# Residuals of adjacency and weight tiles on GpSimd, rounding of weights on ScalarE, in a two-layer graph kernel

**Profile.** The page is one execution under the profiler, slowest core; times in us unless marked ns, Lnnn a source line. Parts: engine busy times, 40 slices in busy tenths (PEclk is TensorE's granted clock), DMA queues, the critical chain, the costliest instruction groups (busy, mean ns, idle before and its releaser), DMA issues.

```text
span 829.3 us, 14407 instructions
## 1 busy us (share of the span) xinstructions
PE 776.2 (94%) x4704; PEld 677.4 (82%) x4704; DVE 621.1 (75%) x1393; ACT 467.5 (56%) x945; POOL 158.9 (19%) x167
## 2 busy tenths in 40 slices
PE   5878999999999999999999999999999999999897
PEld 3667889787897878788897888978788797888786
DVE  5579777877777867868677877777778787775775
ACT  4256556565665655656565655656566566565331
POOL 2122301312031311304013130131202222020200
PEclk9699999999999999999999999999999999999999
DMA  6132112121210213102221121212111121200000
GB/s 215 58 114 83 51 52 78 51 77 51 91 54 32 76 51 126 51 0 76 101 76 51 51 76 51 76 51 76 51 53 73 51 76 52 70 8 1 26 26 25
DMA packets 35737, 51.97 MB, mean 63 GB/s; under 512 B 1664, under 2 KB 19328, under 8 KB 35712
## 3 DMA queue, kind: packets, MB, share of 16 engines
q1 hardware_dynamic: 35712, 51.65, 18.7%
HBM read 43.26 MB, written 8.39 MB: 62 GB/s over the span
## 4 chain that ended last, share of the span: by engine, by line
PE 75%; DVE 12%; issue 8%; ACT 3%; POOL 1%; DVEq 0%; POOLq 0%; DMA 0%; ACTq 0%; SPq 0%
PE bank_s L752 7%; PE bank_s L754 6%; PE bank_s L753 6%; PE bank_t L854 6%; PE agg L752 6%; PE agg L753 6%; PE agg L754 6%; PE att L752 6%; PE att L754 6%; PE att L753 6%; PE bank_t L752 5%; PE bank_t L753 4%; PE bank_t L754 4%; DVE h_hi L537 2%; DVE p_hi L686 2%
## 5 line engine op out<-in xcount | busy, mean ns | idle before, releaser
L752 PE MATMUL att<-v_hi,p_hi 128*128 128x258 f32 x512 | 155.3, 303 | 11.3 <-DVE p_lo L695 11.3
L434 ACT ACTIVATE a_t<-bank_t 128x512 f32<-128x512 f32 x128 | 76.4, 597 | 139.3 <-PE bank_t L854 125.7
L754 PE MATMUL att<-v_hi,p_lo 128*128 128x258 f32 x512 | 144.9, 283 | 0.0
L753 PE MATMUL att<-v_lo,p_hi 128*128 128x256 f32 x512 | 144.8, 283 | 0.0
L491 ACT ACTIVATE bank_s<-bank_s,gk 128x512 f32<-128x512 f32 x121 | 80.1, 662 | 101.2 <-PE bank_s L754 97.6
L561 DVE TENSOR_TENSOR a_lo<-a_t,a_hi 128x512 fp32r<-128x512 f32 x128 | 92.1, 719 | 47.9 <-ACT a_hi L515 47.1
L655 DVE TENSOR_TENSOR pf<-bank_s,a_t 128x512 f32<-128x512 f32 x121 | 83.4, 689 | 59.2 <-ACT bank_s L491 57.2
L752 PEld LDWEIGHTS att<-v_hi,p_hi 128*128 128x128 f32 x512 | 97.0, 189 | 16.2 <-issue 13.5
L752 PE MATMUL agg<-a_hi,h_hi 128*128 128x512 f32 x256 | 103.1, 403 | 2.7 <-DVE a_lo L561 2.7
L753 PE MATMUL agg<-a_lo,h_hi 128*128 128x512 f32 x256 | 101.8, 398 | 0.0
L754 PE MATMUL agg<-a_hi,h_lo 128*128 128x512 f32 x256 | 101.7, 397 | 0.0
(11 more groups left out here) (141 smaller groups left out, 1568.0 us busy)
## 6 DMA issues: line engine op xcount, KB each, us to landing
rows<-in_adj_dram SPq DMA_DIRECT2D x32, 1024.0 KB, 5.0
x_in<-in_x_dram SPq DMA_DIRECT2D x16, 512.0 KB, 4.0
out_dram<-o_sb SPq DMA_DIRECT2D x16, 512.0 KB, 3.0
x<-in_L_gnn_W_dram SPq DMA_DIRECT2D x1, 256.0 KB, 8.8
x<-in_L_gnn_Wq_w_dram SPq DMA_DIRECT2D x1, 256.0 KB, 9.0
x<-in_L_gnn_Wk_w_dram SPq DMA_DIRECT2D x1, 256.0 KB, 9.0
x<-in_L_gnn_Wv_w_dram SPq DMA_DIRECT2D x1, 256.0 KB, 7.2
b_all<-in_L_gnn_b_dram SPq DMA_DIRECT2D x1, 128.0 KB, 7.5
```

Source lines behind the costliest of these rows:

```text
L434: act.activation(a_t[:, s // KT, s % KT], bank_t[:, :], ACT.Copy).then_inc(a_t_ready, 1)
L752: pe.matmul(dst, l_hi, r_hi, start=start, stop=False)
L753: pe.matmul(dst[:, 0:n], l_hi, r_lo, start=False, stop=False)
L754: return pe.matmul(dst, l_lo, r_hi, start=False, stop=stop)
```

**Old kernel.**

- median of 3 runs: 829.0 us (828.88 to 830.88)
- span of the profiled execution: 829.3 us
- TensorE matmul busy: 776.2 us (94%)
- VectorE busy: 621.1 us (75%)
- ScalarE busy: 467.5 us (56%)
- GpSimd busy: 158.9 us (19%)
- VectorE p_lo, 128 times: 97.3 us, 760 ns each
- VectorE a_lo, 128 times: 92.1 us, 719 ns each
- VectorE p_hi, 128 times: 65.6 us, 512 ns each
- ScalarE a_hi, 112 times: 70.9 us, 633 ns each
- granted TensorE clock: at or near full outside 20 to 40 us

**Reference program.**

```python
def gnn0(h, adj, W, b):
    n = adj.sum(axis=-1, keepdims=True)
    h = einsum('bni,io->bno', h, W) + b
    return einsum('bnm,bmo->bno', adj, h) / n

def gnn1(x, adj):                       # with Wq, Wk, Wv and their biases
    query, keyt, value = x @ Wq.T + bq, x @ Wk.T + bk, x @ Wv.T + bv
    weight = adj * exp(einsum('bqd,bkd->bqk', query, keyt))
    weight = weight / sum(weight, axis=2, keepdims=True)
    return einsum('bqk,bkd->bqd', weight, value)

h = maximum(layernorm(x), 0);  x = x + gnn0(h, adj, W, b)
h = maximum(layernorm(x), 0);  x = x + gnn1(h, adj)
```

**Modification.**

- `a_lo` of every tile is computed on GpSimd, in each step behind the layer-norm operations and ahead of the bias additions.
- `p_lo` of every tile is computed on GpSimd, behind the output addition of the step.
- `p_hi` is rounded on ScalarE, ahead of the copy of the transposed tile.
- `pf` has two buffers; VectorE waits for `p_lo` of two steps back instead of one.
- In the first turn the bias addition to x (`xb`) is done on VectorE in steps 4 and 5, and GpSimd's powers for the second half of item 0 come in step 2.
- In the steps that end layer 0 a memset of one column stands in VectorE's queue behind the wait for the statistics.

The transposes stay on TensorE.

```diff
-        pf = sb("pf", [P, Q])
+        pf = sb("pf", [P, 2, Q])
+        pad = sb("pad", [P, 1])
...
@@ GpSimd, setup
                 rstd_x(0, 0)
-                rstd_x(0, 1)
-                pool.wait_ge(biases_in, 4 * 16)
-                add_b0(0, 0)
@@ GpSimd, step (behind the o_sb addition)
+                if layer1:
+                    pool.wait_ge(p_hi_ready, nth(TILES, b, s))
+                    pool.tensor_tensor(p_lo[:, s % 2], pf[:, s % 2], p_hi[:, s % 2],
+                                       ALU.subtract).then_inc(p_lo_ready, 1)
                 if s in (11, 15) and after:
                     rstd_x(a + 1, 0 if s == 11 else 1)
-                ready = relu_steps(i, s - 1, layer1, layer0)
-                if ready:
...
-                if s == 3 and layer0:
-                    add_b0(a, 1)
-                if s == 11 and after:
-                    add_b0(a + 1, 0)
                 norm = norm_steps(i, s, layer1, layer0)
                 if norm:
...
+                if layer0:
+                    pool.wait_ge(a_hi_ready, nth(TILES, a, s))
+                    pool.tensor_tensor(a_lo[:, s % 2], a_t[:, s // KT, s % KT], a_hi[:, s % 2],
+                                       ALU.subtract).then_inc(a_lo_ready, 1)
+                ready = relu_steps(i, s - 1, layer1, layer0)
+                if ready:
...
+                if s == 2 and layer0 and not layer1:
+                    rstd_x(a, 1)
+                if s == 3 and layer0 and layer1:
+                    add_b0(a, 1)
+                if s == 11 and after:
+                    add_b0(a + 1, 0)
@@ ScalarE, step
+                if layer1:
+                    if not layer0 and s > KT:
+                        act.wait_ge(pv_done, nth(TILES, b, s - 2))
+                    act.wait_ge(p_ready, nth(TILES, b, s))
+                    act.activation(p_hi[:, s % 2], pf[:, s % 2], ACT.Copy).then_inc(p_hi_ready, 1)
                 if layer0 and not first:
-                    act.wait_ge(p_ready, nth(TILES, a - 1, s))
                     tile_of_a(a, s)
@@ VectorE
-            def tile_lo(a, s):
-                dve.wait_ge(a_hi_ready, nth(TILES, a, s))
-                dve.tensor_tensor(a_lo[:, s % 2], a_t[:, s // KT, s % KT], a_hi[:, s % 2],
-                                  ALU.subtract).then_inc(a_lo_ready, 1)
@@ first_turn
+                if s in (4, 5):
+                    half = slice(QT * (s - 4), QT * (s - 4) + QT)
+                    dve.tensor_tensor(xb[:, half], x_in[:, half],
+                                      b0_all[:, None, :].to_broadcast([P, QT, C]),
+                                      ALU.add).then_inc(xb_ready, 1)
@@ step
-                    tile_lo(a, s)
...
-                    dve.wait_ge(p_lo_ready, nth(TILES, b, s - 1))
-                    dve.tensor_tensor(pf[:, :], score_bank(s, layer0), a_t[:, c, t],
+                    dve.wait_ge(p_lo_ready, nth(TILES, b, s - 2))
+                    dve.tensor_tensor(pf[:, s % 2], score_bank(s, layer0), a_t[:, c, t],
                                       ALU.mult).then_inc(p_ready, 1)
...
-                if layer1:
-                    if not layer0 and s > KT:
-                        dve.wait_ge(pv_done, nth(TILES, b, s - 2))
-                    dve.wait_ge(p_ready, nth(TILES, b, s))
-                    dve.tensor_copy(p_hi[:, s % 2], pf[:, :]).then_inc(p_hi_ready, 1)
                 if norm:
...
                     dve.wait_ge(bn1, nth(KT, n, QT * cc + 2 * pair + 1))
-                if layer1:
-                    dve.wait_ge(p_hi_ready, nth(TILES, b, s))
-                    dve.tensor_tensor(p_lo[:, s % 2], pf[:, :], p_hi[:, s % 2],
-                                      ALU.subtract).then_inc(p_lo_ready, 1)
+                    dve.memset(pad[:, :], 0.0)
...
-                if layer0 and not first:
-                    tile_lo(a, s)
```

More of the change, by code:

```diff
@@ L407, in step @@
                                        ALU.mult).then_inc(ln1_ready, 1)
+                if layer0:
[4 more added lines that the diff above has]
+                if ready:
+                    n, c, pair = ready
+                    r = QT * c + 2 * pair
+                    pool.wait_ge(h1_ready, nth(KT, n, r + 1))
+                    pool.tensor_tensor(x1[:, r:r + 2], x1[:, r:r + 2],
+                                       bv_all[:, None, :].to_broadcast([P, 2, C]),
+                                       ALU.add).then_inc(x1b_ready, 1)
+                if s == 2 and layer0 and not layer1:
[4 more added lines that the diff above has]
+                    add_b0(a + 1, 0)
             turns(pool, step, setup)
```

**Forecast.** The prediction took TensorE to bound the kernel. From 829 us it added 24 us for step 11 and 6 us for short steps and took off 21 us for recovered waits: 838 us, range 820 to 852.

**After the run.** Run time went up by 5.0%.

After the change the kernel takes 872.75 us (median of 4 runs, 872.45 to 873.46); before it took 829.06 us (median of 4). The ratio is 1.0498 (95% interval 1.0462 to 1.0535): slower by 5%. The forecast was 838 us with a range of 820 to 852, so the direction was right and the size far too small.

What follows compares the result with a forecast made beforehand.

Steps and rivals of the forecast that it cites:

- TensorE bounds, and each wait counts: Steady middle: TensorE is busy 96.34 us of 100, works in order, and each new wait costs its full length.
- A wait of 4.1 us in step 11, 24 us over six items: Step 11: adjacency residual, queued behind two layer-norm operations on GpSimd, makes TensorE wait 4.1 us per steady item, +24 us.
- Freed VectorE makes the moments early, and about 815 us result (the other side): Step 11 waits under 1 us, both old waits go, giving about 815 us; chance of faster 0.25.
- One us per item for short steps, 6 us: Short steps: transposition to residual takes about as long as TensorE's work meanwhile; 1 us added per item, +6 us.
- Two waits recovered, -21 us: Waits of 1.86 us before transposes and 1.48 us before attention product go: about -11 and -10 us over the items.
- The first item even: First item, taken as bound by VectorE and clock: no gain or loss.

**Why the prediction was right in direction and wrong in size.**

The main cause is the residual of adjacency on GpSimd. It comes too late for the aggregation, and TensorE, which works in order, waits: 49.9 us in all, against 2.7 us before. With this operation alone put back on VectorE the kernel took 828.58 us (ratio to before 0.9968, 0.9948 to 0.9988); with it alone moved, and the weights' rounding and residual left on VectorE, it took 868.65 us (1.0464, 1.0441 to 1.0487). After the whole change it takes 872.75 us.

The steps of the forecast that failed are two terms of its sum: the clock behind the new waits was put at nothing and cost 12.3 us, and 6 us for the short steps stood for 27.5 us.

**TensorE bounds, and each wait counts: right.** TensorE was busy for 94 to 96 us of 100 before and after, and bringing VectorE from 75% to 46% of the span did not make the kernel faster.

**A wait of 4.1 us in step 11, 24 us over six items: right.** Measured were 3.39 us idle, and 21.3 us by the starts of the same matmuls in both traces. The residual stood in GpSimd's queue behind two operations of the layer norm, and these waited for VectorE's moments. With the residual ahead of them in that step it is in time there, and the kernel takes 859.64 us (1.0363, 1.0334 to 1.0393); a wait of 2.41 us comes up one step later.

**Freed VectorE makes the moments early, and about 815 us result (the other side): wrong.** The moments stand behind `ht_lo` in VectorE's queue, and VectorE sat idle for 3.00 us until ScalarE had rounded the tile that `ht_lo` needs. So at that place VectorE's load did not hold them back.

**The clock: missing from the sum.** Around the end of the 3.39 us wait the clock fell, and TensorE ran at 1.2 GHz (granted clock 0.50 from 467.20 to 470.00 us): the six aggregation matmuls started 0.43 instead of 0.23 us apart. In the six joint items this is 12.3 us, over half of the wait itself once more. The trace of the kernel before had shown it on a smaller scale: behind two of its six waits of 1.86 us the granted clock was 0.50, which cost it 3.0 us.

**One us per item for short steps, 6 us: the term that was most too small.** The other aggregations of the joint items start 21.6 us later, and the transposes and value projections behind them 5.9 us. The forecast took the way from transposition to residual, with GpSimd's 1.29 us at its end, to be about as long as what TensorE does meanwhile. What it left out is how little room there had been. At a place where TensorE now waits 0.40 us, the residual had ended only 0.28 us ahead of its aggregation (436.84 against 437.12 us), and on GpSimd it takes 0.6 us longer (1.29 us against 0.69 us). The Trainium skill, page "GPSIMD Engine Reference", section "Engine selection", calls an elementwise operation with two inputs about two times slower there than on VectorE; this trace agrees (1.29 us against 0.69 us). The queue adds to it: in all four shorter waits of an item (0.35 to 0.98 us) the residual started with no idle time before it, behind powers or behind the residual of the weights that the same change had put there. But it had been held up for 1.0 us in one of the four and for 0.2 to 0.3 us in the others, so that there the longer operation is the larger part. In the wait of 0.98 us the copy of the tile was late too: ScalarE began it 0.86 us after the transposes (0.40 us before the change), with the rounding of the weights, which the change had put there, just ahead of it.

**Two waits recovered, -21 us: right in size, but VectorE's relief is not shown to be the reason.** Both were gone, the one of 1.48 us ahead of the attention product fully and the one of 1.86 us ahead of the transposes down to 0.15 us at most; in the joint items that is -28.3 us, with smaller waits and the 3.0 us of half clock. Either move alone takes the 1.48 us wait away. The other one went down to about 0.7 us with the weights' move alone, which brought a new wait of 1.89 us for `ht_lo`, shortly ahead of it. And with the residual of adjacency ahead of the powers in step 11 and the xb addition moved from step 11 to step 13, it stood at 0.98 us again in all six items; so after the whole change the longer wait shortly ahead of it may well have covered it in part. Behind both old waits stand VectorE operations that were long beside an operation of GpSimd (a rounding of 1.90 us has a median of 0.43 us), and the change gives GpSimd more to do.

**The first item even: right by luck.** It came out at -0.1 us, but out of two large parts. TensorE's waits for the residual of adjacency rose from 2.7 to 15.1 us in the first 84 us, while a wait of 3.7 us for another product of VectorE and the half clock behind it went away (mean granted clock from 20 to 40 us 0.66 before, 1.00 after). With the residual back on VectorE the first turn was 8.9 us shorter than before the change, while the joint items were 3.9 us longer; so what is left of the change, 0.3%, comes from the first turn and not from the weights' move in the steady items.

So 24 + 6 - 21 should have been 21 + 22 + 6 + 12 + 7 - 28, and about 2 us at the end; the 7 us are some 3,900 steps too small to be told one by one, and stay open. How much of the loss is order and how much the slower operation? With the residual ahead of the powers in step 11, and the 2.41 us xb addition moved out of that step too, the kernel took 848.95 us (1.0202, 1.0164 to 1.024). By the spans of the profiled executions that is 24.3 us of 44.7 us for the crowding around steps 11 and 12. The other 20.4 us went with the residual off GpSimd, 7.0 us of them in the first turn. Whether a lighter queue in the remaining steps would save part of them wasn't tried.

**What to carry to other kernels.**

An engine at 20% of the span is not a place with free latency. Before an operation is moved there, read from the trace how long before its use the result is ready in every step, and compare that with the time that the operation will take longer; list what stands ahead of it in that queue, and what those operations wait for. If a wait appears on the bounding engine, look whether waits already in the trace have a lower granted clock behind them, and add the matmuls at that clock to the price. When an order is mended, look one step further: here the wait moved from step 11 to step 12 until a second operation was moved too, and then a third wait came back in part.

**What the runs showed of the hardware beside that.**

- Around or shortly behind a wait of 3.39 us on TensorE the clock fell to 1.2 GHz in all six joint items. With a wait of 2.41 us, the order in step 11 turned round, it did so in one of six; with 1.86 us, in the kernel before, in two of six; with 1.89 us, the residual of adjacency back on VectorE, in none of six.
- An operation of VectorE with two SBUF inputs can take far longer beside one of GpSimd: 2.93 us, begun 0.02 us behind an xb addition of 2.39 us, against 0.69 us alone. One with an input in PSUM kept its time: `ht_lo` took 0.68 us while GpSimd's next residual ran. The Trainium skill, page "GPSIMD Engine Reference", section "Specifications", says that GpSimd shares its SBUF interfaces with VectorE, and names instructions with two SBUF inputs among those that contend; these rows agree.
